# Moving the f16 rounding of the mixing values from ScalarE to VectorE for five of eight units

## The edit

For units 3 to 7 ACT no longer rounds the silu's result to the upper half; DVE does it by `tensor_copy`, in a loop of six that stands in DVE's order ahead of the last norm of unit u-1, of the piece of the solve that precedes the feed, and of the feed. Waits and counts of the other engines stay.

```diff
                     nc.scalar.activation(vs[half][0:rows, :], m.ps[0:rows, t % BANKS, :], ACT.Silu, scale=1.0 / WS).then_inc(v_act, 1)
-                    act.wait_ge(v_act, ONE + n + 1)
-                    if t == 0:
-                        act.wait_ge(o_ready, ONE + u * H)
-                    nc.scalar.activation(v_h[g][0:rows, half * 512:half * 512 + 512], vs[half][0:rows, :], ACT.Copy).then_inc(v_hi, 1)
+                    if u < VALUES_ON_DVE:
+                        act.wait_ge(v_act, ONE + n + 1)
+                        if t == 0:
+                            act.wait_ge(o_ready, ONE + u * H)
+                        nc.scalar.activation(v_h[g][0:rows, half * 512:half * 512 + 512], vs[half][0:rows, :], ACT.Copy).then_inc(v_hi, 1)
...
+            def values(u):
+                for t in range(VH):
+                    g, half = t // 2, t % 2
+                    rows = GROUPS[g][1] * SEQ
+                    dve.wait_ge(v_act, ONE + u * VH + t + 1)
+                    if t == 0:
+                        dve.wait_ge(o_ready, ONE + u * H)
+                    nc.vector.tensor_copy(v_h[g][0:rows, half * 512:half * 512 + 512], vs[half][0:rows, :]).then_inc(v_hi, 1)
...
                 if u + 2 < UNITS:
                     rows_over(u)
+                if VALUES_ON_DVE <= u + 2 < UNITS:
+                    values(u + 2)
                 if u >= 1:
                     last_norm(u - 1)
                 if late or u == 0:
...
+VALUES_ON_DVE = 3
```

## What the kernel has to compute

```python
patches = patchify(images, P)
h = jnp.einsum('bnd,ed->bne', patches, W_proj) + b_proj + pos_emb[None, :, :]
...
n = layernorm(x, ln1_w, ln1_b)
q = l2norm(jax.nn.silu(n @ Wq).reshape(b, t, H, K))
k = l2norm(jax.nn.silu(n @ Wk).reshape(b, t, H, K))
v = jax.nn.silu(n @ Wv).reshape(b, t, H, V)
beta, alpha = jax.nn.sigmoid(n @ Wb), jax.nn.sigmoid(n @ Wa)
o = gdn_recurrence(q, k, v, alpha, beta).reshape(b, t, H * V) @ Wo
x = x + o
h = layernorm(x, ln2_w, ln2_b)
x = x + (jax.nn.gelu(h @ W1 + b1, approximate=False) @ W2 + b2)
...
for _ in range(LOOPS):      # 2
    z_norm = _rmsnorm(z, norm_w)
    ...                     # softmax router, top 2 of 8 experts
    mixed = mixed + flat_cw[:, e:e + 1] * _swiglu(flat_z, w1[e], w3[e], w2[e])
    z = z + mixed.reshape(B, S, D)
```

## The kernel as it stood

| | before |
|---|---|
| time, median of 3 runs | 1215.85 us (1214.13 to 1216.41) |
| the profiled execution | 1218.07 us, span 1216.3 us |
| busy PE / DVE / ACT / POOL | 990.6 / 732.9 / 563.4 / 461.2 us |
| silu of the values, L683 on ACT | x48, median 593 ns |
| upper half of the values, L687 on ACT | x48, median 630 ns |
| lower half of the values, L814 on POOL | x48, median 1157 ns, longest 7320 ns |

### Profiler output for the unedited kernel

One profiled execution on the slowest core, in us unless ns is written; L12 is line 12 of the kernel. 1 busy time (PEld: TensorE's weight loads), 2 busy tenths in 40 slices (PEclk: granted clock), 3 DMA queues, 4 the chain that ended last, 5 costly groups with the idle time before them and its releaser, 6 DMA issues. The chain is left out here.

```text
span 1216.3 us, 24674 instructions
## 1 busy us (share of the span) xinstructions
PE 990.6 (81%) x8380; PEld 715.9 (59%) x8381; DVE 732.9 (60%) x1978; ACT 563.4 (46%) x1106; POOL 461.2 (38%) x354
## 2 busy tenths in 40 slices
PE   6869888778879988498888379999995489999990
PEld 6756555444657875476778346666665346666660
DVE  6845469798468687656763644444447744444446
ACT  4549887655564546287551423333233523233320
POOL 5740164441874425134212034444330157344420
PEclk9989999888999998799997589999995589999995
DMA  6303412031201000635625711111116211111117
GB/s 230 123 18 86 122 44 81 18 103 51 59 12 34 13 1 12 237 93 217 243 87 231 262 48 52 58 54 56 56 44 160 79 45 59 56 52 57 55 44 237
DMA packets 80211, 109.18 MB, mean 90 GB/s; under 512 B 48864, under 2 KB 53568, under 8 KB 78592
## 3 DMA queue, kind: packets, MB, share of 16 engines
q1 hardware_dynamic: 68672, 78.98, 20.5%
q0 software_dynamic: 8256, 22.56, 5.9%
q10 hardware_dynamic: 3200, 6.56, 1.8%
HBM read 68.94 MB, written 39.12 MB: 89 GB/s over the span
## 5 line engine op out<-in xcount | busy, mean ns | idle before, releaser
L1313 POOL DMA_INDIRECT y_d<-e_ys,e_target x86 | 84.9, 987 | 221.4 <-DVE e_ys L1667 217.6
L1496 ACT ACTIVATE e_gt_h<-ps 128x512 f16<-128x512 f32 x86 | 51.3, 597 | 227.4 <-PE ps L1399 227.4
L1389 PE MATMUL ps<-experts_hi,e_xt_h 128*128 x344 | 132.1, 384 | 0.7 <-ACT e_xt_h L1487 0.4
L1389 PE MATMUL ps<-experts_hi,e_xt_l 128*128 x344 | 131.8, 383 | 0.0
L1389 PE MATMUL ps<-experts_lo,e_xt_h 128*128 x344 | 131.6, 383 | 0.0
L1655 DVE SCALAR_TENSOR_TENSOR e_raw<-ps,e_raw 128x512 f32<-128x512 f32 x86 | 59.5, 692 | 100.5 <-PE ps L1389 100.4
L1303 POOL DMA_INDIRECT e_raw<-zn_d,e_token x86 | 83.7, 973 | 84.4 <-DMA zn_d<-e_wide 60.0
L1659 DVE TENSOR_TENSOR e_gt_l<-ps,e_gt_h 128x512 f16<-128x512 f32 x86 | 59.4, 691 | 66.4 <-ACT e_gt_h L1496 66.4
L1409 PE MATMUL ps<-experts_hi,e_gt_h 128*128 x344 | 93.8, 273 | 3.1 <-DVE e_gt_l L1659 3.1
L1409 PE MATMUL ps<-experts_hi,e_gt_l 128*128 x344 | 93.8, 273 | 0.0
L1409 PE MATMUL ps<-experts_lo,e_gt_h 128*128 x344 | 93.8, 273 | 0.0
(11 more groups left out here) (271 smaller groups left out, 2874.1 us busy)
## 6 DMA issues: line engine op xcount, KB each, us to landing
g_square<-experts_dram SPq DMA_DIRECT2D x14, 512.0 KB, 6.8
t_xin<-x_dram SPq DMA_DIRECT2D x8, 864.0 KB, 4.6
experts_hi<-ehi_d SPq DMA_DIRECT2D x4, 1536.0 KB, 16.5
experts_lo<-elo_d SPq DMA_DIRECT2D x4, 1536.0 KB, 20.4
gram_d<-g_gsb SPq DMA_DIRECT2D x128, 40.5 KB
g_gram<-gram_d SPq DMA_DIRECT2D x4, 1296.0 KB, 6.0
g_gram<-experts_dram SPq DMA_DIRECT2D x10, 512.0 KB, 6.6
zn_d<-e_wide SPq DMA_DIRECT2D x16, 288.0 KB, 2.7
```

The lines of the kernel that those rows point to most:

```text
L1313: nc.gpsimd.indirect_dma_start(m.y_d, bass.IndirectOffsetOnAxis(ap=target[:, q:q + 1], axis=0), ys[q % 2][:], None).then_inc(scattered[q % ...
L1389: last = nc.tensor.matmul(m.ps[:, 2 * p + c, :], x, w[:, bass.ds(e * (KD * FE) + k * FE, FE)], start=(n == 0), stop=(n == 3 * KD - 1))
L1496: nc.scalar.activation(gt_h[:], m.ps[:, GT, :], ACT.Copy).then_inc(gt_hi, 1)
```

## Measured

Change in run time: +0.3%.

The kernel with the change takes 1222.53 us (median of 20 runs, 1219.92 to 1226.62); the kernel before, on the same chip beside it, 1217.65 us (median of 20, 1213.94 to 1225.0). The ratio is 1.003 with a 95% interval of 1.0017 to 1.0043: slower by 2 to 5 us. The profiled execution has a span of 1220.7 us against 1216.3.

The account below looks back on a forecast made before the run. The prediction took ACT's gelu, reached after a ring filled by POOL's subtractions, to pace PE. Its terms summed to 0 to 10 us slower, likeliest +6, mostly the postponed solve: 1222 us, range 1214 to 1229.

Parts of the forecast that it names:

- The step that carried it: DVE loses what it did during the values; the postponed solve is most of the likeliest +6 us.
- ScalarE leaves the ring at best 1 us earlier, because GpSimd's subtractions fill it: Values of five units: 3.8 us off ACT, but POOL's six subtractions fill 7.74 us; at best about 1 us gained each.
- Copies and subtractions keep each other out, 1.65 us a tile: In the ring, DVE and POOL exclude each other: a tile takes about 1.65 us instead of 1.29, some 2 us more per unit.
- A copy costs about 0.3 us, since three roundings of 432 columns took 0.74: On DVE, one upper-half copy should cost about 0.3 us, judged from three roundings of 432 columns in 0.74 us.
- The postponed piece holds up the feed of turn 2 by about 4 us: Turn 2: the solve's piece, about 5 us, starts behind the last copy and delays the feed, about +4 us.
- Turn 3 costs +3 us: Turn 3: the solve's piece likewise starts behind the last copy and holds up the feed, about +3 us.
- Turns 1, 4 and 5 cost 0 to 1.3 us each: Turns of units 1, 4 and 5 have no solve beside the values and cost 0 to +1.3 us each.
- The delay passes on through the store and the experts' loads: Behind the solve's end stand its store and the experts' loads, for which ACT waited 19.12 us; the delay passes on.

## Looking back

### Why the prediction was right, and where it was not

In what follows the ring is the round of silu on ScalarE, upper half, lower half on GpSimd and free buffer, and a turn is the time in which one unit's MLP, the next unit's mixing and the second next unit's values are worked off together; turn 2 is that of unit 2. The feed is the part of a turn in which ScalarE makes the gelus of the MLP and VectorE their lower halves, and TensorE multiplies them. The forecast was 1222 us, range 1214 to 1229, slower with 0.66; measured were 1222.53 us and a ratio of 1.003 (1.0017 to 1.0043). The step that carried it holds: **the loss is the time that VectorE can no longer use.** Beside the making of the values VectorE had run the norm and, in turns 2 and 3, a piece of the triangular solve. In the change these stand behind six copies that each wait for a silu. What shows that this is the main cause: the kernel before, with ScalarE still making every upper half and only a wait put into VectorE's order up to the sixth of them, took 1222.48 us, a ratio of 1.0038 (1.0021 to 1.0055), the loss of the change without any of its copies.

Point by point:

- *ScalarE leaves the ring at best 1 us earlier, because GpSimd's subtractions fill it.* Right in turns 2 and 4: of the 3.8 us taken off it, it left 0.54 us earlier in turn 2 and, from the table load of the silu to that of the gelu, 0.32 us sooner in turn 4 (8.84 us against 9.16). In turn 3 it left 4.90 us sooner (8.70 us against 13.60), which the forecast did not have; why stands below.
- *Copies and subtractions keep each other out, 1.65 us a tile.* The exclusion is there and a tile took 1.52 us: a copy that alone took 0.41 us lasted 1.08 beside a subtraction. The Trainium skill ("SBUF — State Buffer", section "SBUF: two separate sides") describes the port pair that the two engines share as an exclusive lock; these rows agree. It cost turn 2 nearly nothing: with the solve's piece moved behind the feed, that turn took 40.99 us with copies on VectorE and 40.86 with copies on ScalarE, and the two kernels took 1.0031 and 1.0026 times the kernel before.
- *A copy costs about 0.3 us, since three roundings of 432 columns took 0.74.* Misread: the merged row holds roundings of 432, 288 and 144 columns. The 864 columns in 0.74 us would have given about 0.44 us for 512, and the shortest copy took 0.41.
- *The postponed piece holds up the feed of turn 2 by about 4 us.* The feed's third gelu came 2.54 us later, less than forecast: with almost no subtraction left beside them the norm took 1.26 us in place of 3.08, and from the start of the piece to the feed it was 6.35 us in place of 9.22.
- *A term was missing: TensorE's clock.* ScalarE's wait of 5.97 us left TensorE idle, its granted clock fell from 1.00 to 0.50, and the turn lost another 2.46 us, which the forecast had put at nothing. Turn 2 as a whole grew by 5.00 us in the profiles, 4 forecast. The clock's part is not the same in every execution: with the same wait as before (2.88 us) it stayed at 1.00 in one profile and fell to 0.57 in another, where the turn took 40.23 us instead of 38.92.
- *Turn 3 costs +3 us.* This step failed. Turn 3 with the wait behind it took 61.24 us against 61.84. The solve there had starved GpSimd before, one subtraction lasting 7.3 us, and ScalarE had waited 4.39 us for it ahead of its last silu; that wait is most of the 4.90 us by which it now left the ring sooner. In the change the last subtraction is starved as long (7.55 us), but by then no silu waits for it; ScalarE's new wait for VectorE in the feed (4.29 us) took the place of the old one, and the granted clock fell to 0.50 behind either.
- *Turns 1, 4 and 5 cost 0 to 1.3 us each.* In the profiles +0.56, +1.48 and +0.24; unchanged turns differed by up to 2.7 us between profiles, so this is neither confirmed nor refuted.
- *The delay passes on through the store and the experts' loads.* Right: the solve ended 5.06 us later, counted from turn 1 (117.50 us against 112.44), and from its end to the next row of scaling it was 25.59 us, before 25.69.

The nearness of the sum is in part luck. The terms as written (+4, +3 and three times 0 to 1.3) add up to 7 to 11 us, and the forecast took 6; in turn 2 a delay sized too large and a missing clock nearly cancelled (4 against 2.54 and 2.46), and the 3 us of turn 3 did not come.

What stays open: the kernel with copies on VectorE only in turns 1, 4 and 5 was still slower by a ratio of 1.0022 (1.0007 to 1.0037), and with copies only in turns 2 and 3 by 1.0041 (1.0024 to 1.0057); together that is more than the change's 1.0030. The fall of the clock in the unchanged turn 2 accounts for 1.3 us of the first in its profile; the rest was not traced. The wait added to the kernel before stood in turns 1, 4 and 5 as well, so how the loss divides between the solve's turns and the others is not shown; that moving the solve's piece alone in the kernel before cost a ratio of 1.0026 (1.0009 to 1.0043) says that the solve's part is not small. Nor is it shown why the same move in the change, which took 2.93 us off turn 2, took only 0.9 us off the whole. The middle of the forecast was also 6 us over the 1215.85 us known then; against the runs beside it the loss was 4 to 5.

### What to carry to other kernels

Work moved to an engine that is busy 60% of the time is not free even where its instructions fit: six copies of 0.4 us stood in VectorE's order for 8 us, because each waited for another engine, and what stood behind them was on the path. Before moving an instruction, look at what the receiving engine does in that window and where it would go. A wait added alone to the unchanged kernel is a cheap test of whether the order or the work costs the time, and a stretch in which TensorE runs dry is paid for a second time, in some executions, by its clock.

### What the runs showed of the hardware that was not expected

A dense row of VectorE's two-input instructions keeps GpSimd out for long: one subtraction that takes 1.15 us lasted 7.55 us, from 473.54 to 481.09, while the norm, ten pairs of the solve's products and subtractions, at 0.54 to 0.55 us a pair, and the first two subtractions of the feed ran on VectorE; the pairs run from 474.57 to 479.34. The first of them, in the kernel after, turn 3:

```profile
474.57 0.55 DVE L904 TENSOR_TENSOR g_prod<-g_square 128x162 f32<-128x162 f32 x2
```

The reverse does not hold of every GpSimd instruction. Timelines of POOL and of DVE in the kernel after, turn 1:

```profile
395.65 6.33 POOL L796 TENSOR_TENSOR g_rk<-g_norm,minus_half 128x36 f32<-128x36 f32 x1
```

```profile
397.11 0.46 DVE L1010 TENSOR_TENSOR g_gsb<-g_sq,g_gsb 128x288 f16<-128x288 f32 x1 [0.67 <-ACT g_gsb L716]
397.97 0.46 DVE L1010 TENSOR_TENSOR g_gsb<-g_sq,g_gsb 128x288 f16<-128x288 f32 x1 [0.41 <-ACT g_gsb L716]
```

GpSimd's power of 128 by 36 elements spans 6.33 us (the median of the eight in this kernel is 6.26), and VectorE's subtractions, with two inputs in SBUF, ran in it at their usual 0.46 us; spans on GpSimd are rough, but these two lie well inside. The Trainium skill's section on the two sides of SBUF says that the holder keeps the port pair for the whole instruction; for the subtraction the rows agree; for the power they do not, as far as its span can be trusted, and the measurement decides.
